# Two-layer attention kernel: the second layer's products with V, two chunks of keys at a time

**Profiler page.** How to read it: one execution, slowest core, us unless ns; L and a number is a source line. 1 busy time by engine, 2 the same in 40 slices (tenths; PEclk the granted TensorE clock), 3 DMA queues, 4 the chain that set the end, 5 groups by cost and what they waited for, 6 DMA issues and landing times.

```text
span 4144.4 us, 67445 instructions
## 1 busy us (share of the span) xinstructions
PE 3837.9 (93%) x24080; PEld 3025.2 (73%) x24080; DVE 2588.2 (62%) x5305; ACT 1903.4 (46%) x3756; POOL 1169.8 (28%) x1018
## 2 busy tenths in 40 slices
PE   5899999999999997888879999999999999978888
PEld 4688888888888886544357888888888888864443
DVE  5565665656565666677365665657565666667783
ACT  1444454545445452266414454545444454523563
POOL 2323242323323222221113242323323242232120
PEclk8899999999999998788679999999999999987796
DMA  4111010101101110000021010101101010100000
GB/s 139 49 29 32 22 39 22 34 24 29 37 27 32 29 59 29 12 13 15 13 76 57 22 39 22 34 24 29 37 27 32 22 42 21 57 28 14 15 14 31
DMA packets 62898, 137.97 MB, mean 33 GB/s; under 512 B 10402, under 2 KB 11172, under 8 KB 61988
## 3 DMA queue, kind: packets, MB, share of 16 engines
q1 hardware_dynamic: 60132, 127.64, 10.8%
q10 hardware_dynamic: 2368, 5.24, 0.4%
HBM read 73.08 MB, written 9.44 MB: 20 GB/s over the span
## 4 chain that ended last, share of the span: by engine, by line
PE 81%; DVE 8%; issue 4%; ACT 3%; POOL 1%; DMA 1%; DVEq 1%; POOLq 0%; SPq 0%; ACTq 0%
PE psum L231 20%; PE psum L232 19%; PE psum L233 19%; PE psum L747 10%; PE psum L911 4%; PE psum L896 3%; PE psum L887 2%; DVE junk L1544 2%; PE psum L877 2%; PE psum L730 2%; DVE nm L1547 1%; ACT p L1177 1%; DVE sumT L1566 1%; DVE pT_lo L1396 1%; PE psum L969 1%
## 5 line engine op out<-in xcount | busy, mean ns | idle before, releaser
L1396 DVE TENSOR_TENSOR pT_lo<-psum,pT_hi 128x512 fp32r<-128x512 f32 x1024 | 678.8, 684 | 340.6 <-ACT pT_hi L1083 340.6
L1075 ACT ACTIVATE probs<-psum,stat 128x896 f32<-128x896 f32 x512 | 517.8, 1011 | 686.0 <-DVE stat L1380 681.4
L1083 ACT ACTIVATE pT_hi<-psum 128x512 fp32r<-128x512 f32 x1024 | 552.7, 593 | 238.8 <-PE psum L747 238.7
L1380 DVE TENSOR_REDUCE stat<-psum 128x1 f32<-128x896 f32 x512 | 554.1, 1082 | 106.6 <-PE psum L730 55.3
L231 PE MATMUL psum<-pT_hi,v_lo 128*128 128x256 f32 (+1 forms) x2048 | 595.7, 291 | 4.2 <-DVE pT_lo L1396 4.2
L232 PE MATMUL psum<-pT_lo,v_hi 128*128 128x256 f32 (+1 forms) x2048 | 575.4, 281 | 0.0
L233 PE MATMUL psum<-pT_hi,v_hi 128*128 128x256 f32 (+1 forms) x2048 | 574.9, 281 | 0.0
L747 PE MATMUL psum<-ident,probs 128*128 128x128 f32 x3584 | 520.6, 274 | 16.1 <-DVE pT_lo L1396 15.0
L231 PE MATMUL psum<-kT_hi,qT_lo 128*128 128x512 f32 (+1 forms) x1024 | 453.2, 443 | 43.2 <-issue 26.7
L747 PEld LDWEIGHTS psum<-ident,probs 128*128 128x128 f32 x3584 | 417.1, 140 | 48.7 <-DVE pT_lo L1396 17.7
L1177 ACT ACTIVATE p<-psum 128x512 f32<-128x512 f32 (+3 forms) x768 | 324.6, 501 | 228.6 <-PE psum L896 225.2
(11 more groups left out here) (242 smaller groups left out, 8178.5 us busy)
## 6 DMA issues: line engine op xcount, KB each, us to landing
swp<-raw SPq DMA_DIRECT2D x160, 256.0 KB, 3.5
w_st<-in_wq SPq DMA_DIRECT2D x64, 256.0 KB, 3.5
w_st<-in_wo SPq DMA_DIRECT2D x64, 256.0 KB, 3.3
pr_x<-in_x SPq DMA_DIRECT2D x1, 4096.0 KB, 14.6
xn<-in_x ACTq DMA_DIRECT2D x2, 2048.0 KB, 9.5
w_st<-in_wk SPq DMA_DIRECT2D x16, 256.0 KB, 3.5
w_st<-in_wv SPq DMA_DIRECT2D x16, 256.0 KB, 2.6
g_scratch<-xn SPq DMA_DIRECT2D x2, 2048.0 KB, 7.7
```

Of the source, the lines that this page charges most:

```text
L1075: act.activation(probs[:, t % 3, :], psum[:, 2 * (t % 2):2 * (t % 2) + 2, :] .rearrange("p a n -> p (a n)")[:, 0:KEYS], ACT.Exp, bias=stat ...
L1083: act.activation(pT_hi[:, (t // 2) % 2, 4 * k:4 * k + 4, (t % 2) * P:(t % 2 + 1) * P], psum[:, TA + k, :].rearrange("p (k n) -> p k n", k= ...
L1380: dve.tensor_reduce(stat[:, 0, t % 4:t % 4 + 1], psum[:, 2 * (t % 2):2 * (t % 2) + 2, :] .rearrange("p a n -> p (a n)")[:, 0:KEYS], AX.X, ...
L1396: dve.tensor_tensor(pT_lo[dst], psum[:, TA + k, :].rearrange("p (k n) -> p k n", k=4), pT_hi[dst].bitcast(F), ALU.subtract).then_inc(s["t_ ...
```

**Old kernel.**

| | before |
|---|---|
| median of 3 runs | 4131.43 us (4129.7 to 4141.04) |
| profiled execution: its own time, its span | 4146.1 us, 4144.4 us |
| busy TensorE (matmul) | 3837.9 us, 93% |
| busy VectorE | 2588.2 us, 62% |
| busy ScalarE | 1903.4 us, 46% |
| chain that ended last | TensorE 81%, VectorE 8%, issue 4%, ScalarE 3% |
| of it L911 / L896 / L887 / L877 | 4% / 3% / 2% / 2% |
| granted clock, 1780 to 1820 us and 3800 to 3840 us | 0.87 and 0.96 of full speed |
| TensorE and VectorE busy, 3800 to 3840 us | 36.03 and 30.02 of 40 us |

**Reference program.**

```
q = (x @ Wq) ... 32 heads of 16;  k, v: 8 heads of 16, each serving 4 query heads
q, k = rope(q), rope(k)
scores = q @ k^T / sqrt(16);  causal mask
ctx = softmax(scores) @ v
s = ctx @ Wo
```

**Patch.** The products with V no longer run in each step. In an odd step those of the chunk before and of this one run behind each other. `p1` gets a fourth buffer, as a chunk's probabilities are kept one step longer. For the room `sumT` moves into the second layer's part of SBUF, and the scratch space for dynamic DMA is set to 1024.

```diff
-        p1 = sbuf(ctx, "p1", [P, 3, GQ, 512])
-        sumT = sbuf(ctx, "sumT", [P, 2, S])
+        p1 = sbuf(ctx, "p1", [P, 4, GQ, 512])
...
+            sumT = sbuf(phd, "sumT", [P, 2, S])
...
-                    blk = p1[:, c % 3, :, 0:P]
+                    blk = p1[:, c % 4, :, 0:P]
...
-                        last = pe.matmul(psum[VS * j:VS * (j + 1), Y1, at:at + w], v_st[:, i, g, :], p1[:, c % 3, j, 0:w],
+                        last = pe.matmul(psum[VS * j:VS * (j + 1), Y1, at:at + w], v_st[:, i, g, :], p1[:, c % 4, j, 0:w],
...
                         if x_turn(g, c):
                             stack_T(x_turn(g, c))
-                        pv1(g, c)
+                        if c % 2:
+                            pv1(g, c - 1)
+                            pv1(g, c)
...
-                    act.activation(p1[:, c % 3, j, 0:w], psum[:, KM + n % 3, 0:w], ACT.Exp).then_inc(s["km_exp"], 1)
+                    act.activation(p1[:, c % 4, j, 0:w], psum[:, KM + n % 3, 0:w], ACT.Exp).then_inc(s["km_exp"], 1)
...
-    nc = bacc.Bacc("TRN2", target_bir_lowering=False, num_devices=1)
+    nc = bacc.Bacc("TRN2", target_bir_lowering=False, num_devices=1, dynamic_dma_scratch_size=1024)
```

**Estimate beforehand.** TensorE was taken to set the pace in the second layer's attention, stopping each step for VectorE; 64 x 0.32 - 32 x 0.14, 16 us more, gave 4147 us, 8 times in 10 between 4105 and 4182 us.

**After the run.** The kernel needs nearly the same time, 0.37% more.

| | before | after |
|---|---|---|
| median of 12 runs each | 4130.95 us (4120.98 to 4147.57) | 4147.18 us (4144.1 to 4151.27) |
| ratio to before | 1 | 1.0037, 95% interval 1.0024 to 1.0049 |
| profiled execution: its own time, its span | 4146.1 us, 4144.4 us | 4151.18 us, 4149.4 us |

The change costs 16 us, 0.37%. The profiled execution of before was one of its slowest, so the two spans differ by 5 us only.

The account below looks back on a forecast made before the run.

Parts of the forecast that it names:

- The ring: Second layer's attention: with three query scores held, the second step's fourth score needs the fifth maximum, 3.77 us into the pair.
- The length of a pair: Pair held by the fifth maximum: 3.77 us, then 0.05, 0.32, 0.48 and a double set of 1.84 us, 6.46 us.
- The price of such a pair: Pair held by the fifth maximum: 6.46 us against 2 x 3.07 = 6.14 us, 0.32 us more, the join's saving included.
- Two thirds of the pairs as the first kind: Of 96 pairs in two batches, 64 lose 0.32 us each and 32 with shorter maxima win 0.14 us: 16 us more.
- the forecast's mix: Over both batches, 64 pairs losing 0.32 us each and 32 winning 0.14 us each, 16 us more in all.
- The join: Between two sets of products with V: about 0.14 us fixed per set, removed once per pair, about 13 us over 96 pairs.
- The way to the other side: Maxima keep up across pairs: each saves 0.14 and 0.24 us, 36 us in all, about 4095 us; over 0.3% faster: chance 0.27.

**Why the prediction came out at the right time, and where its reasons failed.**

In this part a pair is two neighbouring steps; a single set is the products with V of one step, a double set those of a pair behind each other; a batch has a main part, the steps with query scores and their maxima, and an end, the 18 steps behind them. The ring is the three PSUM banks that each kind of score takes in turn, so that a score waits until the one three before it has been read.

The main cause, as measured: grouping the products regroups TensorE's dense and thin stretches, and with them the stretches in which its clock is granted at half speed (1.2 instead of 2.4 GHz). A pair of steps 8 and 9 takes 5.70 us at full clock, but with the clock at half during its double set it takes 7.2 us, the double set alone 3.14 instead of 1.64 us. In the main part the change loses 8 and 15 us in the two batches profiled (273 and 280 us against 265), and a part of that lies at VectorE's long reciprocals, which lose work that ran beside them. In the end it gives back 6 and 8 us (52 and 50 us against 58). Run apart, pairs in the last 18 steps alone made the kernel 18 us faster (ratio 0.9957), pairs in all other steps alone made it slower (1.0043), and both together are the 1.0037 of the change, 16 us. The parts do not add up, since an end behind a paired main part takes 53 us with no pair in it. The fourth buffer, the moved tile and the smaller scratch space alone changed nothing (0.9998).

- *The time.* 4147 us was forecast, 4147.18 us measured. The agreement is partly luck: the sum had none of the terms of the clock, which were the largest, and they partly cancelled.
- *The length of a pair whose last query score waits in the ring for VectorE's fifth maximum of a full 512 columns: right, for one kind of pair.* Forecast was 6.46 us, with that score 3.82 us after the start (3.77 us and 0.05 us for the release, a term that no row shows); steps 6 and 7 measured 6.43 us and 3.74 us, with a wait on VectorE ahead of that score.
- *The price of such a pair, 0.32 us: mis-sized.* It was set against twice one step of 3.07 us. That was a step 8, whose pair with step 9 took 5.85 us, not 6.14. Single steps 6 and 7 take 5.85 us as well, so their pair costs 0.58 us.
- *"Two thirds of the pairs as the first kind", that is, 64 of 96 pairs held by the fifth maximum and 32 that gain: the step that failed.* At full clock three of the six kinds of pair win (0.26, 0.67 and 0.14 us) and three lose (0.22, 0.58 and 0.40 us). A group without reciprocals comes out at +0.13 us for its six pairs, where the forecast's mix has about 1 us (16 us over 16 groups). Over a whole main part the lengths at full clock add about 2 us. The ring is a true mechanism, but it is nearly paid for; it is not the 16 us.
- *The join, 0.14 us that a set costs on top of its columns: about right.* Two sets of 512 columns take 1.85 us up to the next score at full clock (1804.11 to 1805.96 us) against twice 0.99, so 0.13 us.
- *Left out, the clock.* All rows that the sum stood on were at full clock. In the pairs of steps 8 and 9 the clock fell during the products in 9 of 12 cases of groups 0 to 5, and then they took 7.2 to 7.3 us. Run singly the same steps took 5.82 to 5.86 us at full clock in all 36 cases of three other profiles. With only these pairs undone the kernel took 4128.87 us, 0.9981 of before; had the ring been the cause, it would have become slower. The same is seen over all pairs without reciprocals in groups 1 to 5: those at full clock lie within 0.03 us of the mean of their kind, and what the others took beyond it comes to 10.8 us per batch with single sets (mean of six profiled main parts, 3.5 to 12.5 us) and to 16.7 us with double sets (mean of four, 15.8 to 19.3 us). In all, about 2 us of the main part's 14 us per batch (counted to the end of its last pair) are the lengths at full clock, 3.9 us lie in the pairs at the reciprocals, and about 8 us lie at the clock. This split is an estimate: no double set at the reciprocals ran at full clock, and a fall that is taken away in one pair can come back in another. With the pairs of steps 8 and 9 and those at the reciprocals both undone the kernel took 0.9985 of before, no better than with either undone alone (0.9981 and 0.999).
- *Left out, the reciprocals.* In groups with two reciprocals of 3.3 us, a single set of products ran beside the second. Paired, TensorE stood 4.25 us (1.61 before) for the maximum behind it, and VectorE then waited 3.27 us (1.63 before) for a double set at half clock: 15.08 instead of 13.84 us for the pair. With only these six pairs undone the kernel took 4132.0 us (0.999 of before).
- *Left out, the last 18 steps.* They were counted as ordinary pairs, though they have no maxima to wait for. They ran at half clock throughout before and at a mean of 0.66 and 0.72 of full clock after.
- *The way to the other side*, maxima that keep up and a kernel of 4095 us, did not come about as such, but there was a faster kernel in the change: that with pairs only where no maxima are left, 4119.76 us against 4137.71 us.

The Trainium skill, "TensorE: Matmul & The Clock Gate", section "A second HAM failure mode: psum-queue depth-cycling", says that in one kernel frequent short pauses between groups of matmuls, as PSUM banks are cycled, made the clock swing between its two levels and cost throughput. The traces agree in part: with pairs in the last 18 steps, scores ran at 0.98 behind double products, and the next double products at 0.50; with single sets there, and pauses too (1.94 of 2.20 us busy in a stretch of scores), the clock did not swing but stayed at 0.50. The Trainium skill, on the same page in section "What's actually happening", ties the clock to how busy the engine has recently been. The profile's busy share does not tell that apart here: the last 18 steps of before were 93% busy (54.49 of 58.34 us) and at half clock to their end.

What stays open: which pair the clock falls in. The scores and transposes ahead of a fall and ahead of no fall looked alike (4.07 and 4.05 us, 3.79 and 3.76 us busy). And why the loss with pairs everywhere but at the reciprocals vanished wholly: those pairs had become 3.9 us per batch longer by the change, but undone they were 6.8 us per batch shorter, and the main part 10 us. What was not run is the kernel with only the pairs of steps 6 and 7 undone, which lose most at full clock. So it is not shown that the pairs at the reciprocals and of steps 8 and 9 are special: undoing others might do as much, by moving the stretches at half clock.

**What to carry to other kernels.**

Before moving work of TensorE, cut the stage into stretches of one kind and read the granted clock of each: the same products took 1.64 us in one group and 3.14 us in another. In this kernel it paid to gather dense matmuls where the clock lies at half and the rest of the step waits for other engines, as in the last 18 steps (58 to 50 us), and to leave them spread where they fill the waits of a tight ring or of a long operation of another engine. And time the parts of such a change apart: one part of this one is worth 18 us, hidden under the loss of the other.

**What was not expected of the hardware.**

- A stretch can be 93% busy by the profile and yet stay at 1.2 GHz for 58 us; here it consists of scores on 64 of the array's 128 rows, with short waits for ScalarE, and of products in four sets of 32 columns.
- The spread of the kernel before, 27 us over its 12 runs, has a source of this kind: over 29 further runs the time rose as the mean granted clock fell (4127.75 us at 0.938, 4148.66 us at 0.930). And in one execution of the same schedule the same 610 VectorE and 371 ScalarE instructions of the main part took 255.1 us in the first batch, at a mean clock of 0.91, and 264.9 us in the second, at 0.85.
- What runs ahead of a part changes the clock in it: behind a main part with pairs, an end without any took 53 us at a mean clock of 0.63, instead of 58 us at 0.50. Why is not shown.
